# A graph-attention and expert kernel: the last tile in halves with one f32 product, x loaded ahead of W, and new orders

**Profile.** The page is one execution under the profiler, slowest core; times in us unless marked ns, Lnnn a source line. Parts: engine busy times, 40 slices in busy tenths (PEclk is TensorE's granted clock), DMA queues, the critical chain, the costliest instruction groups (busy, mean ns, idle before and its releaser), DMA issues.

```text
span 117.0 us, 2052 instructions; the slowest of 8 cores (116.0 to 117.0 us)
## 1 busy us (share of the span) xinstructions
PE 108.6 (93%) x548; PEld 75.6 (65%) x548; DVE 91.1 (78%) x255; ACT 97.5 (83%) x247; POOL 87.9 (75%) x120
## 2 busy tenths in 40 slices
PE   5885999899799999999999999999999999999990
PEld 1464979775565676676767478585657666657860
DVE  4589548999899995898999929997689666579442
ACT  4256879999988799979989987979999889999920
...
DMA packets 2891, 5.68 MB, mean 49 GB/s; under 512 B 320, under 2 KB 1216, under 8 KB 2880
## 3 DMA queue, kind: packets, MB, share of 16 engines
...
HBM read 4.51 MB, written 1.05 MB: 47 GB/s over the span
## 4 chain that ended last, share of the span: by engine, by line
PE 79%; DVE 8%; DMA 3%; ACT 3%; issue 2%; POOLq 1%; SPq 1%; DVEq 0%; ACTq 0%
PE Z L575 6%; PE Y L586 6%; PE Y L592 6%; PE Z L578 6%; PE Z L576 6%; PE Y L587 6%; PE Z L561 6%; PE Z L565 5%; PE Z L562 5%; DMA tok_in<-in_tok_dram 3%; PE F L466 3%; PE Z L447 3%; PE F L494 3%; PE F L489 3%; PE F L477 2%; PE F L473 2%
## 5 line engine op out<-in xcount | busy, mean ns | idle before, releaser
L1077 POOL TENSOR_TENSOR h_lo<-h,h_hi 128x512 fp32r<-128x512 f32 x31 | 39.8, 1293 | 12.9 <-ACT h_hi L743 12.8
L935 DVE TENSOR_TENSOR h<-Z,route 128x512 f32<-128x512 f32 x32 | 21.7, 686 | 5.5 <-ACT Z L737 5.4
L737 ACT ACTIVATE Z<-Z,t_col,s_col 128x512 f32<-128x512 f32 x32 | 23.6, 752 | 0.9 <-PE Z L578 0.7
L926 DVE SCALAR_TENSOR_TENSOR h_lo<-Z,h_hi 128x512 fp32r<-128x512 f32 x32 | 21.3, 683 | 3.0 <-ACT h_hi L731 2.9
L743 ACT ACTIVATE h_hi<-h 128x512 fp32r<-128x512 f32 x32 | 19.9, 636 | 2.8 <-DVE h L935 2.5
L731 ACT ACTIVATE h_hi<-Z 128x512 fp32r<-128x512 f32 x32 | 18.9, 601 | 0.7 <-PE Z L578 0.3
L575 PE MATMUL Z<-h_hi,e_hi 128*128 128x512 f32 x32 | 15.7, 491 | 0.8 <-POOL e_lo L1081 0.8
L586 PE MATMUL Y<-h_hi,eo_hi 128*128 128x512 f32 x32 | 14.0, 437 | 0.0
L592 PE MATMUL Y<-h_lo,eo_hi 128*128 128x512 f32 x32 | 12.8, 399 | 0.0
L578 PE MATMUL Z<-h_lo,e_hi 128*128 128x512 f32 x32 | 12.7, 396 | 0.0
L587 PE MATMUL Y<-h_hi,eo_lo 128*128 128x512 f32 x32 | 12.6, 394 | 0.0
...
## 6 DMA issues: line engine op xcount, KB each, us to landing
...
```

Source lines behind the costliest of these rows:

```text
L737: act.activation(Z2[:, i % 2, :], Z2[:, i % 2, :], ACT.Relu, bias=t_col[:, 1, e:e + 1], scale=s_col[:, 1, e:e + 1]).then_inc(s.h2_relu_rea ...
L926: dve.scalar_tensor_tensor(h1_lo[d][:, :], Z1[:, i % 2, :], 0.0, h1_hi[d][:, :].bitcast(F32), ALU.max, ALU.subtract).then_inc(s.h1_lo_read ...
L935: dve.tensor_tensor(by_batch(h2[i % Q_DEPTH]), Z2[:, i % 2, :].rearrange("p (b q) -> p b q", q=C), route[g % 2][:, e, :].unsqueeze(1).broa ...
L1077: pool.tensor_tensor(h2_lo[i % DEPTH][:, :], h2[i % Q_DEPTH][:, :], h2_hi[i % DEPTH][:, :].bitcast(F32), ALU.subtract).then_inc(s.h2_lo_re ...
```

**Old kernel.**

- median of 3 runs (lowest, highest): 118.89 us (118.86, 119.38)
- the profiled execution's own time: 118.82 us
- span of its slowest core (5); of all cores: 117.0 us; 116.0 to 117.0 us
- busy: TensorE, ScalarE, VectorE, GpSimd: 93%, 83%, 78%, 75% of the span
- chain that ended last, share of TensorE: 79%
- granted TensorE clock, core 5 (others): 0.985 (0.995 to 1.000)

**Task.**

```python
# graph attention on LayerNorm(x), in blocks of 64 positions
Wh = h @ W                                   # 128 x 128
e = leaky(Whc @ a, 0.2)
scores = softmax(blocks * e[..., :, None])   # 64x64 diagonal blocks of adj
out = einsum('bcij,bcjf->bcif', scores, Whc)
y = leaky(out @ W1 + b1); y = leaky(y @ W2 + b2); y = y @ W3 + b3
x = x + layernorm(y + out)
# eight experts on LayerNorm(x), weighed per position
w = softmax(mean(x, axis=0) @ Wr + br)
h = relu(bn(einsum('bfd,edh->bfeh', x, W1) + b1))
h = relu(bn(einsum('bfeh,ehk->bfek', h, W2) + b2))
y = einsum('bfeh,ehd->bfed', h, Wo) + bo
x = x + einsum('bfed,fe->bfd', y, w)
```

**Patch.** x's first half is issued ahead of W. The last tile's L2 is done in two halves of 256 columns, the second into a Z1 bank; its L3 is one f32 product per half, from the unsplit h2 and eo, into the banks F[1] and F[0], in place of three products into Y. The last output is Y plus the residual first, and then each half's bank is added. h2_hi.31 and h2_lo.31 are gone. All four orders are new; the diff shows their beginnings and ends and the places around L2.0.

```diff
+        HALVES = (slice(0, N // 2), slice(N // 2, N))
+        Z2_PIECES = [((Z2[:, i % 2, :], slice(0, N)),) for i in range(LAST_TILE)]
+        Z2_PIECES.append(((Z2[:, 1, HALVES[0]], HALVES[0]), (Z1[:, 0, HALVES[0]], HALVES[1])))
+        LAST_PIECES = ((F[1][:, HALVES[0]], HALVES[0]), (F[0][:, HALVES[0]], HALVES[1]))
...
+            sp.dma_start(tok_in[0][:, 0:half], tok[0][:, 0:half]).then_inc(s.x0_landed, 16)
             sp.dma_start(packed[:, 0:PACK_FIRST], pack[:, 0:PACK_FIRST]).then_inc(s.w_landed, 16)
-            sp.dma_start(tok_in[0][:, 0:half], tok[0][:, 0:half]).then_inc(s.x0_landed, 16)
...
+                    for to, cols in Z2_PIECES[i]:
+                        pe.matmul(to, e2_hi[:, e, :], h1_hi[d][:, cols], start=True, stop=False)
+                        pe.matmul(to, e2_lo[:, e, :], h1_hi[d][:, cols], start=False, stop=False)
+                        pe.wait_ge(s.h1_lo_ready, i + 1)
+                        pe.matmul(to, e2_hi[:, e, :], h1_lo[d][:, cols], start=False, stop=True).then_inc(s.z2_done, 1)
...
+                    if i == LAST_TILE:
+
+                        for k, (to, cols) in enumerate(LAST_PIECES):
+                            pe.wait_ge(s.h2_ready, i + 1 + k)
+                            pe.matmul(to, eo[:, e, :], h2[i % Q_DEPTH][:, cols], start=True, stop=True).then_inc(s.last_done, 1)
+                        return
...
-                if name == "h2_lo":
-                    dve.wait_ge(s.h2_hi_ready, i + 1)
-                    dve.wait_ge(s.y_done, i - DEPTH + 1)
-                    dve.tensor_tensor(h2_lo[i % DEPTH][:, :], h2[i % Q_DEPTH][:, :], h2_hi[i % DEPTH][:, :].bitcast(F32),
-                                      ALU.subtract).then_inc(s.h2_lo_last, 1)
...
+                        dve.wait_ge(s.y_done, LAST_TILE)
+                        dve.tensor_tensor(out_sb[g][:, :], Y[:, :], residual[g][:, :], ALU.add).then_inc(s.out_begun, 1)
+                if name == "out_end":
+                    dve.wait_ge(s.out_begun, 1)
+                    for k, (part, cols) in enumerate(LAST_PIECES):
+                        dve.wait_ge(s.last_done, k + 1)
+                        dve.tensor_tensor(out_sb[G - 1][:, cols], out_sb[G - 1][:, cols], part, ALU.add).then_inc(s.out_ready, 1)
...
 PE_ORDER = order("""
-    warm.7 wprep x0_turn.0 x0_turn.1 fdot.0 fdot.1 ends warm.1 turn.0 turn.1 mix.0 mix.1 fdot.2 mlp1.0 mlp1.1 mlp2.0
-    mlp2.1 zmix.0 zmix.1 warm.1 zmlp.0 zmlp.1 fdot.3 turn.2 fdot.4 mix.2 e1_turn.0 e1_turn.1 mlp1.2 zmix.2 x_turn.0
-    x_turn.1 mlp2.2 warm.2 L1.0 L1.1 zmlp.2 router.0 L1.2 L2.0 rw_turn.0 L2.1 y_bias.0 route.0 x1_turn.0 L1.3 L1.4
...
-    L2.29 rw_turn.3 L3.24 L3.25 L2.30 L2.31 y_bias.3 L3.26 L3.27 L3.28 x1_turn.3 L3.29 L3.30 L3.31
+    warm.7 x0_turn.0 wprep x0_turn.1 fdot.0 fdot.1 warm.1 ends warm.1 turn.0 turn.1 mix.0 mix.1 fdot.2 mlp1.0 mlp1.1
+    mlp2.0 mlp2.1 zmix.0 zmix.1 zmlp.0 zmlp.1 fdot.3 turn.2 fdot.4 mix.2 e1_turn.0 mlp1.2 warm.1 e1_turn.1 mlp2.2
+    x_turn.0 x_turn.1 zmix.2 L1.0 L1.1 router.0 zmlp.2 L1.2 rw_turn.0 L2.0 y_bias.0 route.0 x1_turn.0 L2.1 turn.3
...
+    L2.28 L2.29 y_bias.3 L3.24 L3.25 L2.30 x1_turn.3 L1.31 L3.26 L3.27 L3.28 L2.31 L3.29 L3.30 L3.31
 """)
 ACT_ORDER = order("""
...
-    leaky1.2 xt.0 xt.1 exp.3 leaky2.2 feat.0 feat.1 h1.0 h1.1 e2_hi.1 eo_hi.1 ex.0 square.2 h1.2 rw_t.0 h2_relu.0
+    e1_hi.0 e1_hi.1 xt.0 xt.1 leaky2.2 e2_hi.0 exp.3 feat.0 feat.1 e2_hi.1 h1.0 h1.1 ex.0 square.2 rw_t.0 y_bias.0
...
-    h2_hi.26 h2_relu.27 h2_relu.28 h1.30 h2_hi.27 h2_relu.29 h1.31 h2_hi.28 h2_hi.29 rw_t.3 h2_relu.30 h2_relu.31
-    y_bias.3 h2_hi.30 h2_hi.31 x1t.3
+    h2_relu.26 h2_relu.27 h1.29 h2_hi.26 h1.30 h2_relu.28 h2_hi.27 h2_relu.29 y_bias.3 h2_hi.28 h2_hi.29 h2_relu.30
+    h1.31 h2_hi.30 x1t.3 h2_relu.31
 """)
 DVE_ORDER = order("""
-    steady probs_zero w_centre stats_a.0 stats_a.1 centre weigh.0 weigh.1 mask probs.0 probs.1 pt.0 pt.1 stats_a.2
+    steady probs_zero stats_a.0 w_centre stats_a.1 centre mask weigh.0 weigh.1 probs.0 probs.1 pt.0 b3 pt.1
...
-    h2.24 h2.25 h1_lo.26 h1_lo.27 h2.26 h1_lo.28 h1_lo.29 h2.27 out.2 h1_lo.30 h2.28 h2.29 h1_lo.31 h2.30 h2.31
-    h2_lo.31 out.3
+    h2.23 h2.24 h2.25 h1_lo.27 h1_lo.28 h2.26 h2.27 h1_lo.29 out.2 h1_lo.30 h2.28 h2.29 h2.30 h1_lo.31 h2.31 out.3
+    out_end
 """)
```

More of the change, by code:

```diff
@@ L203, in __init__ @@
         self.h2_lo_ready = new("h2_lo_ready")
-        self.h2_lo_last = new("h2_lo_last")
+        self.last_done = new("last_done")
+        self.out_begun = new("out_begun")
         self.y_done = new("y_done")
@@ L338, in bank @@
             return BANK[f"{kind}{i}"]
-        OUT_PIECES = ((slice(0, N),),) * (G - 1) + ((slice(0, N // 2), slice(N // 2, N)),)
+        HALVES = (slice(0, N // 2), slice(N // 2, N))
+        Z2_PIECES = [((Z2[:, i % 2, :], slice(0, N)),) for i in range(LAST_TILE)]
+        Z2_PIECES.append(((Z2[:, 1, HALVES[0]], HALVES[0]), (Z1[:, 0, HALVES[0]], HALVES[1])))
+        LAST_PIECES = ((F[1][:, HALVES[0]], HALVES[0]), (F[0][:, HALVES[0]], HALVES[1]))
+        OUT_PIECES = ((slice(0, N),),) * (G - 1) + (HALVES,)
         def wait_free(engine, use):
@@ L587, in stage @@
                     pe.matmul(Y[:, :], eo_lo[:, e, :], h2_hi[d][:, :], start=False, stop=False)
[L588 to L592, removed]
+                    pe.wait_ge(s.h2_lo_ready, i + 1)
+                    pe.matmul(Y[:, :], eo_hi[:, e, :], h2_lo[d][:, :], start=False, stop=(e == NE - 1 or i == LAST_TILE - 1)).then_inc(s.y_done, 1)
             for name, i in PE_ORDER:
@@ L735, in stage @@
                         act.wait_ge(s.t2_ready, 1)
-                    act.wait_ge(s.z2_done, i + 1)
-                    act.activation(Z2[:, i % 2, :], Z2[:, i % 2, :], ACT.Relu, bias=t_col[:, 1, e:e + 1],
-                                   scale=s_col[:, 1, e:e + 1]).then_inc(s.h2_relu_ready, 1)
+                    for k, (tile, cols) in enumerate(Z2_PIECES[i]):
+                        act.wait_ge(s.z2_done, i + 1 + k)
+                        act.activation(tile, tile, ACT.Relu, bias=t_col[:, 1, e:e + 1], scale=s_col[:, 1, e:e + 1]
+                                       ).then_inc(s.h2_relu_ready, 1)
                 if name == "h2_hi":
@@ L929, in stage @@
                     g, e = i // NE, i % NE
-                    dve.wait_ge(s.h2_relu_ready, i + 1)
                     if e == 0:
@@ L934, in stage @@
                         dve.wait_ge(s.h2_lo_ready, i - Q_DEPTH + 1)
-                    dve.tensor_tensor(by_batch(h2[i % Q_DEPTH]), Z2[:, i % 2, :].rearrange("p (b q) -> p b q", q=C),
-                                      route[g % 2][:, e, :].unsqueeze(1).broadcast_to([P, NB, C]), ALU.mult
-                                      ).then_inc(s.h2_ready, 1)
-                if name == "h2_lo":
-                    dve.wait_ge(s.h2_hi_ready, i + 1)
-                    dve.wait_ge(s.y_done, i - DEPTH + 1)
-                    dve.tensor_tensor(h2_lo[i % DEPTH][:, :], h2[i % Q_DEPTH][:, :], h2_hi[i % DEPTH][:, :].bitcast(F32),
-                                      ALU.subtract).then_inc(s.h2_lo_last, 1)
+                    for k, (tile, cols) in enumerate(Z2_PIECES[i]):
+                        batches = (cols.stop - cols.start) // C
+                        dve.wait_ge(s.h2_relu_ready, i + 1 + k)
+                        dve.tensor_tensor(h2[i % Q_DEPTH][:, cols].rearrange("p (b q) -> p b q", q=C),
+                                          tile.rearrange("p (b q) -> p b q", q=C),
+                                          route[g % 2][:, e, :].unsqueeze(1).broadcast_to([P, batches, C]), ALU.mult
+                                          ).then_inc(s.h2_ready, 1)
@@ L943, in stage @@
                 if name == "out":
                     g = i
-                    dve.wait_ge(s.y_done, NE * (g + 1))
                     dve.wait_ge(s.residual_ready, g + 1)
-                    for half in OUT_PIECES[g]:
-                        dve.tensor_tensor(out_sb[g][:, half], Y[:, half], residual[g][:, half], ALU.add).then_inc(s.out_ready, 1)
+                    if g < G - 1:
+                        dve.wait_ge(s.y_done, NE * (g + 1))
+                        dve.tensor_tensor(out_sb[g][:, :], Y[:, :], residual[g][:, :], ALU.add).then_inc(s.out_ready, 1)
+                    else:
+                        dve.wait_ge(s.y_done, LAST_TILE)
+                        dve.tensor_tensor(out_sb[g][:, :], Y[:, :], residual[g][:, :], ALU.add).then_inc(s.out_begun, 1)
@@ L1042, in stage @@
                     g = i
-                    if g == SPREAD_ON_POOL[0]:
+                    if place(g, SPREAD_ON_POOL) == 1:
                         pool.wait_ge(s.mask_ready, 1)
@@ L1099 @@
 PE_ORDER = order("""
-    warm.7 wprep x0_turn.0 x0_turn.1 fdot.0 fdot.1 ends warm.1 turn.0 turn.1 mix.0 mix.1 fdot.2 mlp1.0 mlp1.1 mlp2.0
-    mlp2.1 zmix.0 zmix.1 warm.1 zmlp.0 zmlp.1 fdot.3 turn.2 fdot.4 mix.2 e1_turn.0 e1_turn.1 mlp1.2 zmix.2 x_turn.0
```

(58 more changed lines are left out.)

**Forecast.** TensorE was taken to be full from about 32 to 114 us, so only start, start of the expert tiles and tail could move; +0.4 -0.3 -0.2 -0.4 +0.2 -0.1 = -0.4 us gave 118.5 us, range 117.7 to 119.4.

**After the run.** New time over old: 1.0378, so slower.

The changed kernel takes 123.59 us (median of 4 runs, 123.18 to 125.88) against 118.88 us for the kernel before on the same chip: 1.0378 times as long, interval 1.0346 to 1.0411. Forecast were 118.5 us, 117.7 to 119.4. The ratios leave disturbed runs out and the medians do not, so differences between kernels are taken from the ratios.

A forecast was written before the change was run, and what follows sets the result against it.

The forecast's parts named there:

- the prediction's first sentence: Dense stretch, about 32 to 114 us: TensorE hardly waits, its work stays nearly the same, so time moves only elsewhere.
- The start: 0.4 us charged for the later W: Kernel start: W lands near 4.38 us, the same 1.98 us chain ends near 6.4 us; 0.4 us lost.
- Early idle time: 0.3 us to come back: TensorE's early 1.5 us wait for the probabilities: mask work leaves that stretch, 0.3 us gained.
- One warm product fewer: Dense work: one warm product fewer on TensorE gives back 0.2 us.
- The start of the tiles: 0.4 us to be gained: Ahead of L2.0: e2_lo wait of 0.8 us shrinks, though rw_turn.0 now stands ahead; 0.4 us gained.
- The tail: 0.2 us lost, 0.1 us gained: Last tile: f32 product about 0.88 us against 0.70, 0.2 us lost; Y addition overlaps the product, 0.1 us gained.
- The strongest way to the other side: Start: later W delays group 0 by 0.8 us, probabilities follow, rw_turn.0 holds TensorE as e2_lo did; 119.4 us.

**Why the prediction was wrong.**

**The main cause.** Three stages take part: x1.3, four VectorE instructions that make the attention output of group 2; probs.4, two VectorE instructions that make the probabilities of group 3; and turn.4, in which TensorE turns these. (h2_lo.6 and h2_lo.8 below are GpSimd's low parts of tiles 6 and 8.) The new orders move VectorE and GpSimd against each other so that, on seven of eight cores, a GpSimd instruction over 512 columns starts up to 0.04 us ahead of a VectorE instruction that reads two SBUF tensors. The VectorE one is then not done until the GpSimd one is: on core 2 it took 1.40 us in place of 0.34 us at the fourth instruction of x1.3 (beside h2_lo.6), and, pushed late by that, 1.54 and 1.40 us in place of 0.42 us at both halves of probs.4 (beside h2_lo.8 and residual.0). TensorE waits 2.2 us for them at turn.4, and on three cores runs 3.4 us at half clock behind the wait. With one semaphore wait added to the changed kernel, which lets h2_lo.6 start only behind x1.3 and holds GpSimd back by about 0.45 us there, the kernel took 1.0032 times the time before in place of 1.0378: 4.1 of 4.5 us are this. With h2_lo.8 held back behind probs.4, so that only x1.3 is stretched, it took 1.0112 times. The clock's share was measured by itself: with nine warm products in TensorE's wait, collisions and all, the ratio was 1.0285, 1.1 us less. From turn.4 to the first product of tile 16 a core at full clock needs 3.8 us, and one at half clock 5.45 us. The 0.4 us that the one wait leaves over are hardly clear of zero; with W loaded first again they stayed (1.0038), and their cause is open.

**The step that failed** is the prediction's first sentence, that TensorE hardly waits from 32 to 114 us and its work stays the same, "so the time can move only" at the two ends. The first half was true of the kernel before and says nothing of a kernel with all four orders new. What kept TensorE full was that probs.4 came early enough, by 0.27 us on core 1 (done at 60.30 us, turn.4 at 60.57 us). The kernel before already had a stretched instruction in x1.3 (1.38 us in place of 0.34 us, on all cores), and no harm came of it, because probs.4 was over 0.02 us before h2_lo.8 began. The new VectorE order puts three instructions in place of two between stats_c.3 and probs.4, so behind a stretched x1.3 it starts 3.2 us later in place of 2.6 us, and then meets h2_lo.8. That this one place in the order decides is read from the traces; no run changed it alone. A reader could have found the stretched instruction, if not where it would lead, by looking at the longest instruction of a line beside its median:

```profile
L852 DVE SCALAR_TENSOR_TENSOR x<-gained,rstd_b,xb x16: 338/346/1376, 21.1 to 77.7; 128x128 f32<-128x128 f32 x16
```

That is core 1 of the kernel before, durations in ns as shortest, median and longest. The longest, at four times the median, ended at 56.84 us, 0.15 us behind h2_lo.6 of GpSimd. It was held up, and no wait row shows it.

The Trainium skill, SBUF — State Buffer, section "Who interferes with whom", states the rule: VectorE and GpSimd share one pair of SBUF ports, and an instruction of VectorE with two SBUF inputs contends with one of GpSimd that reads SBUF; by its section "Terms" the pair is held for the full instruction, and the other one is blocked. The traces agree for the large instructions: the fourth of x1.3 started at 56.89 us and ended at 58.30 us, h2_lo.6 had started at 56.85 us and ended at 58.15 us. They differ for a small one: a GpSimd instruction over 128x4 elements that takes 1.04 us did not hold up probs.4, which ran inside it in its normal time (the last section has the times). Instructions of VectorE with one input in PSUM kept their time beside the same GpSimd work (h2 and h1_lo, 0.68 to 0.69 us over 512 columns), as the rule wants.

**The start: 0.4 us charged for the later W.** The sum put the ready W vector at 6.4 us, 1.98 us behind a landing of W at 4.38 us. On core 2 W landed at 4.10 us, the vector was ready at 5.55 us, 1.45 us behind it, and the first products began at 5.96 us against 6.00 us. Over all eight cores they began at 5.88 to 6.49 us in place of 5.65 to 6.25 us, 0.2 us later in the mean. The chain was mis-sized: on the kernel before the centred W was ready at 3.85 us and then waited until 4.41 us behind the seven warm products, a slack that the later W used up. But the charge had the right sign. With x ahead of W alone the old kernel took 1.0121 times as long, and in the execution that was traced one core of eight met a collision of the same kind at 11 us (probs.1 beside e1_sum: 1.20 us in place of 0.28 us) and ended at 118.9 us, where the other seven ended at 115.9 to 117.0 us. With all the rest new, W first or x first made no difference (1.0038 and 1.0032, both with the one wait).

**Early idle time: 0.3 us to come back.** TensorE's first two waits for the probabilities were 0.55 and 0.38 us on core 2, in place of 1.16 and 0.38 us. On this core 0.6 us came back, twice the estimate, and on core 1 the first wait was gone altogether, in place of 1.10 us, since its first products came later (6.30 us). None of it reached the end. One warm product fewer was to give another 0.2 us; in the kernel with nine added, such a product took about 0.2 us, but no run took one away alone.

**The start of the tiles: 0.4 us to be gained.** The wait of 0.8 us for e2_lo went away, but a new one of 0.9 us ahead of router.0 took its place. Between 22 and 38 us core 1 idled 1.61 us before and 1.56 us after: under 0.1 us gained.

**The tail: 0.2 us lost, 0.1 us gained.** The sizes were right. From the start of the last product of tile 30 to the end of the additions it is 1.98 us (112.71 to 114.69 us, core 1), and it was 1.92 us. That holds only because the new order brings the residual early (done at 112.95 us), which the sum did not name: with the new tail alone in the old order the residual was done at 114.23 us, and the kernel took 1.0082 times as long.

**The strongest way to the other side** was given as a late W and a held rw_turn.0, with 119.4 us. Neither had that effect: rw_turn.0 did not wait, and though W came 1.0 us later, the first products that need it came 0.2 us later in the mean. The risk that did come true was of another kind, a collision between two engines of which the chain that ended last held 8% and 1% in the kernel before, and nothing in the range of 117.7 to 119.4 us stood for it.
